# Expert up weights kept in SBUF, and the shared down products spread over the expert tiles

### Which function is being tuned?

```python
def step(y, p):
    w1, b1, w2, b2, w3, b3, ge = p          # DIM 512, INTER 128, 16 experts
    h = jax.nn.silu(xt @ w1 + b1) * (xt @ w2 + b2)
    return (y + ge[:, None] * (h @ w3 + b3), None)
y, _ = jax.lax.scan(step, jnp.zeros_like(xt), (ew1, eb1, ew2, eb2, ew3, eb3, gate.T))
z = jax.nn.silu(xt @ sw1 + sb1) * (xt @ sw2 + sb2) @ sw3 + sb3
return (y + z).reshape(shape)
...
x = x + _L0_attn_ref(xn, ...) + _L0_ffn_ref(xn, ...)
```

### What was edited?

SBUF tensors are put in another order, so that one tensor of 16 x 1024 floats per partition, `experts`, can lie over `gate`, `yb`, the normalised input and the shared weights in `wqh`/`wql`. Each expert's up weights are loaded into its place in it. The tiles are numbered anew: tiles 0 to 15 belong to experts 0 to 15, and tiles 16 to 47 take what is over, with a register that holds the expert's number. For those 32 tiles SP loads no up weights; ScalarE and VectorE each read the number into a register three tiles ahead and address `experts` by it. The shared up products of the second half stand ahead of the loop, and its eight shared down products are done in tiles 0 to 7, all in one PSUM bank. The first half's results are loaded into eight buffers instead of four.

```diff
+        experts = nc.alloc_sbuf_tensor_at("experts", [P, E, 1024], F32, offset=place["gate"][0])
...
-        partb = [yb[:, j, :] for j in range(4)]
+        partb = [t[:, j, :] for t in (wghf, wglf) for j in range(4)]
...
-        DN = [OU, YE, YI, SC]
+        DN = [[OU, YE, YI, SC], [YI] * NCH]
...
+            def load_up(e):
+                sp.dma_start(experts[:, e, :], wm[e, :, 0:1024]).then_inc(m12_in[e % 4], 16)
...
+            at.before("u", 4)
+            load_up(0)
+            load_up(1)
+            at.before("expg", 3)
+            at.before("gmask", 4)
+            for e in range(2):
+                load_down(wm[e], e, e)
+            at.wait("zlo", 4)
+            load_up(2)
+            load_up(3)
+            shared_bias(1)
+            for e in range(2):
+                load_bias(bdram[e], e, e)
+            hold(sp, u_up, u_count(1, 3))
+            for e in range(2, E):
+                load_down(wm[e], e, e % 2)
+                load_bias(bdram[e], e, e % 4)
+                if e + 2 < E:
+                    if e + 2 == E - 4:
+                        hold(sp, u_down, 2 * NT)
+                    load_up(e + 2)
             hold(sp, slots_made, 1)
-            at.wait("zlo", 4)
-            shared_bias(1)
-            with sp.Fori(0, MT // 4) as q:
+            with sp.Fori(E // 4, MT // 4) as q:
                 for j in range(4):
-                    weights(q * 4 + j, j % 2, j)
-            for t in range(4):
-                sp.dma_start(partb[t], part[t]).then_inc(part_in[t], 16)
+                    k = q * 4 + j
+                    e = sp.value_load(etab[0:1, bass.ds(k, 1)], min_val=0, max_val=E - 1)
+                    load_down(wm[bass.ds(e, 1), :, :].rearrange("o p n -> (o p) n"), k, j % 2)
+                    load_bias(bdram[bass.ds(e, 1), :, :].rearrange("o r n -> (o r) n"), k, j)
+            for t in range(NT):
+                sp.dma_start(partb[t], part[t]).then_inc(part_in, 16)
...
             def w12_hi(k):
-                act.wait_ge(m12_in[k % 2], 16 * (k // 2 + 1))
-                a.activation(w12h[k % 2], raw12[k % 2], ACT.Copy).then_inc(m12_hi, 1)
+                if k < E:
+                    act.wait_ge(m12_in[k % 4], 16 * (k // 4 + 1))
+                    raw = experts[:, k, :]
+                else:
+                    raw = experts[:, bass.ds(later[k], 1), :].rearrange("p o n -> p (o n)")
+                act.wait_ge(m12_lo, k + 1)
+                a.activation(w12h[k % 2], raw, ACT.Copy).then_inc(m12_hi, 1)
...
             for i in range(MT):
+                if E <= i + 3 < MT:
+                    load_number(i + 3)
                 act.wait_ge(m_up, i + 1)
...
-            pe.wait_ge(u_mul, u_count(1, 0))
+            for f in (2, 3):
+                pe.wait_ge(u_mul, u_count(1, f - 2))
+                shared_up(1, f)
+            pe.wait_ge(u_mul, u_count(1, 2))
             turn_x(0)
             turn_x(1)
...
             for i in range(MT):
                 expert_up(i)
                 if i + 2 < MT:
                     turn_x(i + 2)
+                if i < NT:
+                    shared_down(1, i // NCH, [i % NCH])
                 if i:
                     expert_down(i - 1)
                 turn_h(i)
             expert_down(MT - 1)
-            pe.wait_ge(mx_lo, MT)
-            shared_up(1, 2)
-            pe.wait_ge(m_h, MT)
-            shared_up(1, 3)
-            pe.wait_ge(m_ev, MT)
-            pe.wait_ge(mh_lo, MT)
-            pe.wait_ge(b3_in, 32)
-            shared_down(1, 0)
-            shared_down(1, 1)
...
             for i in range(MT):
+                if E <= i + 3 < MT:
+                    load_number(i + 3)
                 dve.wait_ge(m_tanh, i + 1)
...
+                if i < NT:
+                    add_shared(1, i // NCH, [i % NCH])
...
-            add_picked(0)
-            add_picked(1)
-            h_mul(1, 2)
-            for t in range(2, 5):
-                add_picked(t)
-            h_mul(1, 3)
-            add_shared(1, 0)
-            for t in range(5, NT):
-                add_picked(t)
-            add_shared(1, 1)
-            for t in range(NT, NTA):
+            for t in range(NTA):
                 add_picked(t)
```

More of the change, by code:

```diff
@@ L66, in pb @@
             return ctx.enter_context(nc.psum_tensor(name, [P, 512], F32))
+        gate = sb("gate", [P, HG, 512])
+        yb = sb("yb", [P, NCH, 512])
         xnh = sb("xnh", [P, KC, TOK], F32R)
         xnl = sb("xnl", [P, KC, TOK], F32R)
+        wqh = sb("wqh", [P, KC, 512], F32R)
+        wql = sb("wql", [P, KC, 512], F32R)
+        experts = nc.alloc_sbuf_tensor_at("experts", [P, E, 1024], F32, offset=place["gate"][0])
         acc = sb("acc", [P, NT, HID])
@@ L84, in build @@
         etab = sb("etab", [1, MT], I32)
-        wqh = sb("wqh", [P, KC, 512], F32R)
-        wql = sb("wql", [P, KC, 512], F32R)
         wgh = sb("wgh", [P, KC, 512], F32R)
@@ L107, in build @@
         y2 = sb("y2", [P, 512])
-        gate = sb("gate", [P, HG, 512])
-        yb = sb("yb", [P, NCH, 512])
         rs = sb("rs", [P, NCH, 512])
@@ L148, in plain @@
             return t.bitcast(F32)
-        khf, klf, vhf, vlf, zhf, qhf, qlf = [as_f32(name) for name in ("kh", "kl", "vh", "vl", "zh", "qh", "ql")]
+        khf, klf, vhf, vlf, zhf, qhf, qlf, wghf, wglf = [
+            as_f32(name) for name in ("kh", "kl", "vh", "vl", "zh", "qh", "ql", "wgh", "wgl")]
         gflat, rflat, yflat, gmflat = flat(gate), flat(rs), flat(yb), flat(gm)
@@ L207, in build @@
         ntl, base_e, end_e = [qflat[:, 1280 + i * 16:1296 + i * 16] for i in range(3)]
-        rr, bb = [qflat[:, 1344 + i * 32:1376 + i * 32].rearrange("p (k t) -> p k t", k=PICKS) for i in range(2)]
-        ri = qflat[:, 1408:1440].bitcast(I32)
-        rq = qflat[:, 1440:1472]
+        rr, bb, ee_ = [qflat[:, 1344 + i * 32:1376 + i * 32].rearrange("p (k t) -> p k t", k=PICKS)
+                       for i in range(3)]
+        ri = qflat[:, 1440:1472].bitcast(I32)
+        rq = qflat[:, 1472:1504]
         prod = y2[:].rearrange("p (k t n) -> p k t n", k=PICKS, t=NTA)
-        cmp_t = lflat[0:1, 0:MT * (E - 1)].rearrange("p (i e) -> p i e", i=MT)
-        ef = lflat[0:1, 768:768 + MT]
+        cmp_t = lflat[0:1, 0:(MT - E) * (E - 1)].rearrange("p (i e) -> p i e", i=MT - E)
+        ef = lflat[0:1, 768:768 + MT - E]
         HH = [kh[:], vh[:], zh[:], wfh[:]]
@@ L219, in build @@
         b3s = sth[0:2, :]
-        raw12 = [gflat[:, j * 1024:(j + 1) * 1024] for j in range(2)]
         raw3 = [gbc[:, j, :] for j in range(2)]
@@ L238, in build @@
         mo = [rs[:, j, :] for j in range(4)]
-        mb12 = [t[0:2, o:o + 256] for t in (zh, zl) for o in (0, 256)]
+        mb12 = [stl[0:2, 0:256], stl[0:2, 256:512], flat(knh)[0:2, 0:256], flat(knl)[0:2, 0:256]]
         mb3 = [t[0:2, j, :] for t in (woh, wol) for j in (2, 3)]
         picked = [gate[:, j, :] for j in range(4)] + [qhf[:, j, :] for j in range(4)]
-        partb = [yb[:, j, :] for j in range(4)]
+        partb = [t[:, j, :] for t in (wghf, wglf) for j in range(4)]
         PJ = [pb("PJ0"), pb("PJ1")]
@@ L342, in build @@
         u_add = sem("u_add")
-        m12_in = [sem("m12_in0"), sem("m12_in1")]
+        m12_in = [sem(f"m12_in{j}") for j in range(4)]
         m3_in = [sem("m3_in0"), sem("m3_in1")]
@@ L364, in build @@
         m_ev = sem("m_ev")
-        part_in, part_from = xn_out, 16 * 4
+        part_in = sem("part_in")
         mo_out, mo_from = xts_out, 32 * 2
         pk_in, pk_from = mx_in, 16 * (MT // 4)
-        part_free = [sem(f"part_free{j}") for j in range(4)]
         cb_one = sem("cb_one")
@@ L578, in _, with load_down, load_bias @@
             sp.dma_start(idxt[:], slotmap.rearrange("(p i) o -> p (i o)", p=P)).then_inc(idx_in, 16)
[L579 to L587, removed]
+            def load_up(e):
+                sp.dma_start(experts[:, e, :], wm[e, :, 0:1024]).then_inc(m12_in[e % 4], 16)
+            def load_down(row, k, par):
                 hold(sp, m3_lo, k + 1)
                 sp.dma_start(raw3[par], row[:, 1024:1536]).then_inc(m3_in[par], 16)
-                bias = bdram[bass.ds(e, 1), :, :].rearrange("o r n -> (o r) n")
+            def load_bias(bias, k, four):
                 hold(sp, m_dn, k + 1)
@@ L593, in weights @@
                 sp.dma_start(plain(mb3[four]), bias[:, 256:768]).then_inc(mb_in[four], 16)
+            at.before("u", 4)
[19 more added lines that the diff above has]
+                    load_up(e + 2)
             hold(sp, slots_made, 1)
-            at.wait("zlo", 4)
-            shared_bias(1)
-            with sp.Fori(0, MT // 4) as q:
+            with sp.Fori(E // 4, MT // 4) as q:
                 for j in range(4):
-                    weights(q * 4 + j, j % 2, j)
-            for t in range(4):
-                sp.dma_start(partb[t], part[t]).then_inc(part_in[t], 16)
+                    k = q * 4 + j
[4 more added lines that the diff above has]
```

(104 more changed lines are left out.)

### Where does the old version spend its time?

One profiled execution on the slowest core, in us unless ns is written; L12 is line 12 of the kernel. 1 busy time (PEld: TensorE's weight loads), 2 busy tenths in 40 slices (PEclk: granted clock), 3 DMA queues, 4 the chain that ended last, 5 costly groups with the idle time before them and its releaser, 6 DMA issues.

```text
span 2348.8 us, 35057 instructions
## 1 busy us (share of the span) xinstructions
PE 2134.9 (91%) x9788; PEld 1687.2 (72%) x9788; DVE 1836.9 (78%) x3422; ACT 1403.2 (60%) x2716; POOL 1076.4 (46%) x840
## 2 busy tenths in 40 slices
PE   6599999999999999996999999999999999777884
PEld 6477777777777777774777777777777777555653
DVE  3488888888888888865888888888888888466665
ACT  2366666666666666653666666666666666455550
POOL 6245454545354544443454555454545455422216
PEclk9899999999999999997999999999999999898897
DMA  4312121212121212124121212121211121387777
GB/s 171 128 41 64 36 63 36 70 37 63 36 63 36 63 36 66 41 77 157 40 68 36 63 36 63 36 63 37 65 45 54 49 53 50 113 259 247 251 238 237
DMA packets 155566, 198.61 MB, mean 85 GB/s; under 512 B 13831, under 2 KB 90215, under 8 KB 155518
## 3 DMA queue, kind: packets, MB, share of 16 engines
q1 hardware_dynamic: 139742, 163.86, 23.8%
q0 software_dynamic: 7424, 21.00, 3.0%
q10 hardware_dynamic: 8352, 13.17, 1.5%
HBM read 169.65 MB, written 28.33 MB: 84 GB/s over the span
## 4 chain that ended last, share of the span: by engine, by line
issue 41%; POOL 26%; DVE 11%; PE 8%; DMA 7%; ACT 3%; SPq 2%; POOLq 1%; DVEq 0%; ACTq 0%
POOL gm L687 5%; POOL zl L425 5%; DMA gate<-in_wm 4%; POOL ql L694 3%; POOL wol L646 3%; POOL wgl L646 3%; POOL wql L646 2%; POOL vl L708 2%; DVE vwl L1557 1%; DMA gbc<-decay_exponents 1%; POOL kl L694 1%; DVE ql L1789 1%; POOL wkvl L646 1%; ACT qh L1030 1%; DVE yb L1501 1%
## 5 line engine op out<-in xcount | busy, mean ns | idle before, releaser
L425 POOL TENSOR_TENSOR zl<-yb,zh 128x512 fp32r<-128x512 f32 x130 | 172.6, 1328 | 348.5 <-ACT zh L872 348.3
L1085 PE MATMUL OU<-woh,zh 128*128 128x512 f32 x520 | 243.8, 469 | 16.3 <-POOL wol L646 11.9
L1085 PE MATMUL PJ<-xnh,wqh 128*128 128x512 f32 x544 | 225.9, 415 | 24.4 <-DVE t L1538 22.6
L1536 DVE TENSOR_TENSOR t<-PJ,cosb 128x512 f32<-128x512 f32 x160 | 110.2, 689 | 176.0 <-PE PJ L1087 132.8
L1087 PE MATMUL PJ<-xnh,wql 128*128 128x512 f32 x544 | 215.8, 397 | 0.0
L1086 PE MATMUL PJ<-xnl,wqh 128*128 128x512 f32 x544 | 215.3, 396 | 0.0
L890 ACT ACTIVATE qh<-t 128x512 fp32r<-128x512 f32 x128 | 81.0, 633 | 221.5 <-DVE t L1541 221.5
L1085 PE MATMUL PJ<-xnh,wgh 128*128 128x512 f32 x512 | 204.7, 400 | 0.0
L1087 PE MATMUL OU<-woh,zl 128*128 128x512 f32 x520 | 204.5, 393 | 0.0
L1086 PE MATMUL OU<-wol,zh 128*128 128x512 f32 x520 | 204.0, 392 | 0.0
L1087 PE MATMUL PJ<-xnh,wgl 128*128 128x512 f32 x512 | 200.4, 391 | 0.0
(11 more groups left out here) (479 smaller groups left out, 6550.9 us busy)
## 6 DMA issues: line engine op xcount, KB each, us to landing
gbc<-decay_exponents SPq DMA_DIRECT2D x128, 256.0 KB, 4.8
gate<-in_wm SPq DMA_DIRECT2D x48, 512.0 KB, 4.5
stage<-in_wq SPq DMA_DIRECT2D x72, 256.0 KB, 3.9
stage<-in_wg SPq DMA_DIRECT2D x64, 256.0 KB, 2.7
stage<-in_wo SPq DMA_DIRECT2D x64, 256.0 KB, 2.7
gbc<-in_wm SPq DMA_DIRECT2D x48, 256.0 KB, 4.1
expert_rows<-rs ACTq DMA_DIRECT2D x48, 256.0 KB, 4.1
stage<-in_wkv SPq DMA_DIRECT2D x34, 256.0 KB, 2.7
```

The source lines that it names most:

```text
L425: nc.gpsimd.tensor_tensor(lo[:], yb[:, c, :], hi[:].bitcast(F32), ALU.subtract).then_inc(S["zlo"], 1)
L1085: nc.tensor.matmul(out_, a_hi, b_hi, start=first, stop=False)
L1536: v.tensor_tensor(t1[:], PJ[bank][:], cosb[:], ALU.mult)
```

### How fast was the old version?

| what | value |
|---|---|
| time, median of three runs (lowest to highest) | 2355.57 us (2347.49 to 2364.19) |
| the profiled execution: its time, its span | 2350.6 us, 2348.8 us |
| PE busy, share of the span | 2134.9 us, 91% |
| VectorE (DVE) busy | 1836.9 us, 78% |
| ScalarE (ACT) busy | 1403.2 us, 60% |
| GpSimd (POOL) busy | 1076.4 us, 46% |
| DMA traffic | 198.61 MB, mean 85 GB/s |
| up weights `gate<-in_wm` | 48 transfers of 512 KB |
| down weights `gbc<-in_wm` | 48 transfers of 256 KB |
| results `expert_rows<-rs` | 48 transfers of 256 KB |

### What happened to the run time?

New time over old: 0.9955, so close to no change.

The changed kernel takes 2343.26 us (median of 10 runs, 2339.85 to 2346.16) against 2353.77 us of the kernel before (median of 10 runs in the same comparison): ratio 0.9955, 95% interval 0.994 to 0.9969. It is faster by 10.5 us. The forecast was 2328 us.

What follows compares the result with a forecast made beforehand. The prediction took transfers to bound the 48 expert tiles and the stage behind them, and compute the 32 later tiles after the change. Terms -20 - 2 + 3 - 9 = -28 us gave 2328 us, range 2308 to 2346 us.

Steps and rivals of the forecast that it cites:

- +3 us for the start of the loop: Ahead of the loop: two shared up products, 11 us, mostly fit PE's 10.3 us wait for first weights; 3 us lost.
- The stage is bound by transfers: The 48 expert tiles: 1.31 MB a tile takes 5.0 to 5.3 us at 248 GB/s, so transfers bind.
- Late tiles at 4.4 us: The 32 later tiles: compute binds, register loads partly hide; 4.4 us a tile instead of 5.0, 20 us gained.
- Tiles 0 to 15 at 78 us: First 16 tiles: keep their loads, four loaded ahead, eight take a shared down product; 78 us against 80.
- -9 us behind the loop: Behind the loop: transfers bind, and the 2.1 MB read of first-half results can start earlier; about 9 us gained.
- The strongest way to the other side: Expert loop: register loads stall both engines 1.2 us each, shared work stretches early tiles to 6.5 us; end near 2365 us.

### Why the forecast of 2328 us missed

The forecast summed -20 us for tiles 16 to 47, -2 us for tiles 0 to 15, +3 us for the start of the loop and -9 us behind it, -28 us in all. (The first term is 32 tiles times 0.6 us, which is 19.2 us.) Measured were 10.5 us, 9.4 us between the two profiled spans.

**The main cause of the small gain: the shared down products wait in a ring with one PSUM bank.** In tiles 0 to 7 each shared down product needs the PSUM bank that VectorE empties, by its add of the last product, only at the end of its tile's work. The product stands on TensorE ahead of the expert's down product and the turn of h, from which all that VectorE work starts. So the engines took turns: these tiles went from 4.9 to 7.8 us on average (39.24 to 62.50 us for eight), with the DMA engines half idle and a granted clock of 0.75 (1.00 is 2.4 GHz) from 2060 to 2080 us, as part of the matmuls ran at the 1.2 GHz pace (0.43 us apart, not 0.23). With the add alone moved up in VectorE's order the kernel took 2325.56 us, ratio 0.9866 to the kernel before against 0.9955; with the product moved behind the turn of h instead, 2325.9 us. All work was kept in both, and the early tiles took 5.72 us, but for the first in the second of them.

**The cause of the gain that remains: 32 loads of up weights are gone.** Tiles 16 to 47 went from 5.09 to 4.17 us each. With the same loads put back into memory that nobody reads, they took 4.77 us and the kernel 2363.18 us (2357.26 us for the kernel before in the same comparison). So about two thirds of that gain (18.8 of 28.6 us) is lost again by the loads alone. How much of it is transfer rate stays open, since TensorE then waited 15.5 us for small loads of bias rows issued behind them. The rest, 9.7 us, goes with the wait for a load through two buffers and the sync queue, which was read from the trace only.

Step by step:

- *"The stage is bound by transfers", 5.0 to 5.3 us at 248 GB/s.* Half right: without the loads the tiles are faster, but 248 GB/s was no limit. The same 1.31 MB a tile went through in 4.77 us when nobody waited for the up weights, with 283 GB/s over one stretch of 40 us, and with the shared products left out 20 us of early tiles ran at 287 GB/s. A rate seen in a loop that waits for its transfers need not be the rate that bounds it.
- *Late tiles at 4.4 us, for a register load on each of two engines.* The mechanism was right, the price too high. They took 4.14 us where nothing disturbed them, and 4.03 us in a single run with the register reads left out: 0.1 us a tile (0.16 us on average over the stretch), not the 0.4 us forecast. This term was -28.6 us instead of -20.
- *Tiles 0 to 15 at 78 us, with a shared down product in eight of them.* This is the step that failed. It priced the product by its work, six matmuls at 0.23 us, a bias row and an add, and gave no wait to it. The work was priced well (1.6 us a product once the add was moved up), but the order was not followed: who empties the bank, and behind what. The 16 tiles took 95.4 us against 81.9 us before, +13.5 instead of -2; with the add moved up they took 78.0 us (2057.97 to 2135.98 us).
- *+3 us for the start of the loop, as the two shared up products would fill TensorE's idle time.* It was +10.9 us. The two shared up products did fill TensorE's 10.3 us of idle time, but another wait of 4.2 us opened behind them. The rounding of the first turned rows stands in ScalarE's queue behind the last half product's activations: TensorE turned the rows by 2046.4 us, ScalarE took them up at 2048.92 us. The first expert product started at 2050.58 us (2042.02 before), and tile 0 also holds the first shared down product. This was read from the trace only; the 10.9 us stayed with the add moved up.
- *-9 us behind the loop, as the first half's results are read earlier.* It was -5.2 us, and mostly for another reason. In both traces the end follows the last of the 32 gathers that GpSimd issues, from 2292.06 to 2338.41 us before and from 2287.87 to 2328.96 us after, 5.3 us less. In the kernel before, two pieces of shared up work stood between them on GpSimd (1.29 us at 2303.20 and 1.27 us at 2313.82 us, each behind 0.71 us of waiting for ScalarE); they widened two gaps from 0.3 to 2.1 us, 3.7 us in all. The change moves this work ahead of the loop. The earlier reads were not tried by themselves.
- *The strongest way to the other side, early tiles at 6.5 us with reads at their full price, 2365 us.* The early tiles did stretch, and more (7.8 us); the reads did not stall for 1.2 us. By its own terms (32 times 0.24, 8 times 1.5, +3 and -9 us) this sum would be nearer 2369 us.

With the add moved up the kernel lands within 3 us of the forecast 2328 us, but by luck in part: its span is 25.1 us shorter than before, made of +11.0 us at the start, -3.9 us in tiles 0 to 15, -28.7 us in the late tiles and -3.5 us behind the loop, and the misses of single terms cancel.

### What carries over to other kernels?

Work that fills an idle engine can cost more than its own time when it closes a ring. For each piece that is moved into a loop, write down which buffer or bank it needs, which engine frees it and what stands ahead of that release in that engine's order; here moving one 0.68 us add by two places was worth 15.7 us of span, more than the 9.4 us of the whole change.

A loop that waits for its transfers at 81% DMA share isn't proved to be bound by their rate. To tell rate from latency, put the traffic back with nobody waiting for it, and behind everything in its queue that somebody does wait for: here small loads issued right behind the large ones took up the wait, and the answer stayed mixed.

### What did the runs show of the hardware?

- Register reads from SBUF on ScalarE and VectorE, three tiles ahead of their use, cost 0.11 us of a 4.14 us tile (0.16 us on average over 31 tile steps, single run), though one shows as 0.49 us of "issue" on ScalarE; on the sync queue a step with such a read left 1.17 us between issues.
- Mixed traffic of weights, gathers and stores went at 248 GB/s where the engines waited for the up weights (2120 to 2200 us, DMA share 0.81), and at 264 to 283 GB/s with as many bytes a tile and no such wait (2160 to 2280 us, share 0.78 to 0.86).
- In the first eight tiles TensorE had five waits of about 1.5 us. In windows of 7 to 10 us the granted clock was 0.65 to 0.78 from 2065 to 2100 us, but 1.00 around the waits at 2061, 2104 and 2112 us. With the waits gone and the work kept, it was 1.00 from 2060 to 2240 us.
- Bias rows of 4 KB, issued 1.1 us behind a 512 KB load on the same queue, ended TensorE's wait 4.43 us after their issue (2163.24 us).
